# Relative-position attention on one core: single diagonal scores taken from the projection, and the value products of two steps issued together

## The chip, the cores and the metric

One core of one Trainium2 chip runs the whole program. The metric is the device time of one execution in microseconds (us). Before the change it is 2828.12 us, the median of 3 runs (2825.63 to 2830.33).

## The reference, cut to what matters

Two layers: attention with a relative-position term, a residual and a layer norm, then a mixture-of-experts layer. Only the attention is touched. Its shapes are batch 2, 2048 tokens, 16 heads of 16 channels.

```python
def _rel_shift(x):
    B, H, S, L = x.shape
    x = jnp.pad(x, ((0, 0), (0, 0), (0, 0), (1, 0)))
    x = x.reshape(B, H, L + 1, S)
    return x[:, :, 1:S + 1, :]
...
term1 = jnp.einsum('bhqd,bhkd->bhqk', Q, K)
term2 = jnp.einsum('bhqd,kd->bhqk', Q, r)
term3 = jnp.einsum('hd,bhkd->bhk', u, K)[:, :, None, :]
term4 = jnp.einsum('hd,kd->hk', v, r)[None, :, None, :]
scores = (term1 + term3 + _rel_shift(term2 + term4)) / jnp.sqrt(jnp.asarray(dk, dtype=x.dtype))
attn = jax.nn.softmax(scores, axis=-1)
out = jnp.einsum('bhqk,bhkd->bqhd', attn, V).reshape(B, S, H * dv)
```

The shift makes three kinds of scores. Below the diagonal the position term belongs to the query's own row, above it to another row, and on the single diagonal just over the main one (key = query + 1) it is zero, so that score is (query + u) times key alone. With the kernel's storage of queries one place later, that single diagonal lies on the diagonal of a 128x128 square.

## The kernel before

The program runs stage by stage: projection (`stage_project`), attention (`stage_attention`), output projection and norm, routing, experts, combination.

**Projection.** 16 steps (2 batches, 4 chunks of 512 tokens, 2 halves of the channels, `ht`). In a step TensorE makes queries, swapped queries and keys into `pq` (18 matmuls, line 220) and values into `pv` (12 matmuls, line 228). ScalarE writes the high halves of queries and keys into `stg` (lines 256, 258) once an earlier store has left the buffer (line 255), copies values (line 261), and with `high_x` and VectorE's `low_x` (line 282) prepares the next chunk. VectorE multiplies by the rotations (four operations, line 299) and makes low halves (lines 304, 307). GpSimd adds and subtracts (lines 330, 334). SyncE stores `stg` and `vst` to HBM (lines 178 to 190). `pq` has a half for each `ht`, so TensorE goes on with the next step once VectorE is done with the step before the current one (line 214).

**Attention.** 8 turns (batch x four heads) of 4 chunks of 512 queries: 32 chunks. For each chunk two things are computed. First the maxima of each query's scores, one chunk ahead: 80 tiles, five (`k` = 0 to 4) for each pair of head and 128 queries. Tiles 0 to 2 are 512 wide, tile 3 is 384 wide, and tile 4 is the diagonal square against three classes of queries (`LOW`, `HIGH`, `SUP`), 3 x 128 columns (line 543). VectorE reduces tiles 0 to 3 with `reduce_max` (line 765) and tile 4 with a masked reduction (line 769). They go through three PSUM banks (`mx_ps`, `NM` = 3): TensorE may fill a bank once VectorE has released the tile three places before (`take_bank`, line 580). Second, 18 score steps (`STEPS` = 18), each of two pairs of heads: TensorE makes 128 keys x 512 queries for two heads into `sc_ps` (lines 560, 563; the first two steps, `PARTS`, are the squares of `HIGH` and of `SUP`, line 568), ScalarE takes the exponential into `prob` or `joint` (line 709), and TensorE multiplies the values (`values`, line 572, eight matmul records, fp32, 32 columns of the array for each head) one step later. GpSimd keeps the wanted triangle or diagonal of the squares and adds the parts into the four diagonal steps (`join`, lines 807, 825, 835), and the value product of such a step waits for it (line 668).

TensorE's order is written out: in `turn` each step issues the scores of pair 0, some tiles, the scores of pair 1, some tiles, the values of the step before, some tiles. How many tiles, `pace` (line 642) derives from `WEIGHTS`; 82 entries (80 tiles, one transposition of the maxima, one of the output) are spread over a chunk, 4.86 for a full step. At the end of a chunk VectorE copies the accumulator to `summed` (line 783).

## Time and profile before

| | |
|---|---|
| median of 3 runs | 2828.12 us |
| the profiled execution | 2824.35 us, span 2822.4 us |
| TensorE matmul busy in the span | 2414.0 us (86%) |
| VectorE | 2018.8 us (72%) |
| ScalarE | 1454.8 us (52%) |
| GpSimd | 1004.2 us (36%) |
| reductions of the tiles, line 765 | 1240.6 us, 2048 of 651 ns |
| masked reductions, line 769 | 281.7 us, 512 of 550 ns |
| exponentials into `prob`, line 709 | 992.0 us, 1024 of 1021 ns |
| value products, line 575 | 546.1 us, 4096 records |

The projection ends near 160 us, the first tile of the maxima starts at 191.45 us, and the attention ends near 1905 us. The DMA engines are busy until about 260 us and nearly idle in the attention. Busy times of TensorE are the union of records whose ends overlap the next start; the spacing of starts is what a piece of work costs.

### The profile page before, as it was taken

The page shows a single profiled execution, that of the slowest core. Times are in us where ns is not written, and L with a number is a line of the kernel's source. Part 1 is how long each engine was busy: PE and PEld are TensorE (multiplying, and loading weights), DVE is VectorE, ACT ScalarE, POOL GpSimd, SP SyncE. Part 2 cuts the span into 40 slices and gives each one's busy share as a digit, 9 for nine tenths or more (in the row PEclk, how much of TensorE's full clock was granted, in tenths as well). Part 3 has the DMA queues.
Part 4 walks back from the last instruction along what each step waited for, and adds up shares of the span by engine and source line. Part 5 has one row for each costly group of instructions (what it writes and reads, how often), then busy time and mean ns, then how long its engine had stood idle before and what let it go on. Part 6 is the DMA issues. An engine that isn't in the chain of part 4 may idle for free. (4 is left out here: it accounts for less than half of the span.)

```text
span 2822.4 us, 58720 instructions
## 1 busy us (share of the span) xinstructions
PE 2414.0 (86%) x18056; PEld 1255.5 (44%) x18056; DVE 2018.8 (72%) x4416; ACT 1454.8 (52%) x1949; POOL 1004.2 (36%) x1279
## 2 busy tenths in 40 slices
PE   5739999999999999999999999988109999999950
PEld 2313343343433433433433433327108788888840
DVE  4539998998998998998998999926304544454446
ACT  3403666666666666766666766672104444444420
POOL 5613342332432432422423423332371433333026
PEclk9956999999999999999999999998559999999985
DMA  8996011011011011111111111002331211220124
GB/s 218 223 163 239 17 41 42 18 41 41 19 44 36 23 40 36 26 38 36 30 33 36 35 34 29 1 1 67 136 109 67 103 62 67 73 80 30 32 61 142
DMA packets 167838, 180.95 MB, mean 64 GB/s; under 512 B 26392, under 2 KB 150296, under 8 KB 167448
## 3 DMA queue, kind: packets, MB, share of 16 engines
q1 hardware_dynamic: 140360, 116.04, 16.4%
q10 hardware_dynamic: 16896, 29.63, 3.5%
q0 software_dynamic: 10320, 31.99, 3.3%
q8 instruction: 140, 2.29, 0.3%
q14 instruction: 122, 1.00, 0.1%
HBM read 115.32 MB, written 61.87 MB: 63 GB/s over the span
## 5 line engine op out<-in xcount | busy, mean ns | idle before, releaser
L765 DVE TENSOR_REDUCE part<-mx_ps 128x1 f32<-128x512 f32 (+1 forms) x2048 | 1240.6, 651 | 131.9 <-PE mx_ps L538 106.2
L709 ACT ACTIVATE prob<-sc_ps 128x1024 f32<-128x1024 f32 x1024 | 992.0, 1021 | 465.6 <-PE sc_ps L563 275.7
L538 PE MATMUL mx_ps<-kmax,qop 96*128 96x512 f16 (+3 forms) x2400 | 710.8, 349 | 49.8 <-DMA qop<-scratch_qs 45.8
L575 PE MATMUL acc<-prob,vals 128*32 128x512 f32 x4096 | 546.1, 605 | 5.9 <-POOL prob L835 5.9
L538 PEld LDWEIGHTS mx_ps<-kmax,qop 96*128 96x128 f16 x2400 | 209.7, 98 | 593.0 <-DVE part L765 330.7
L807 POOL TENSOR_SCALAR_AFFINE_SELECT prob<-prob 128x256 f32<-128x256 f32 x256 | 103.9, 406 | 1009.9 <-ACT prob L709 1009.9
L1337 PE MATMUL gu<-xh,half 128*128 128x256 f16 (+1 forms) x3744 | 397.4, 259 | 5.8 <-DVE xh L1431 5.8
L563 PE MATMUL sc_ps<-qop,kexp 97*128 97x512 f16 (+3 forms) x1280 | 360.3, 347 | 4.0 <-ACT joint L709 0.8
L1337 PEld LDWEIGHTS gu<-xh,half 128*128 128x128 f16 x3744 | 328.5, 98 | 46.6 <-issue 13.1
L1448 DVE SCALAR_TENSOR_TENSOR hid<-gu,ball,act_out 128x256 f32<-128x256 f32 (+1 forms) x312 | 140.4, 450 | 290.8 <-ACT act_out L1389 289.6
L560 PE MATMUL sc_ps<-qop,kexp 97*128 97x512 f16 (+3 forms) x1152 | 327.9, 348 | 4.6 <-ACT prob L709 4.1
L1389 ACT ACTIVATE act_out<-gu,ball 128x256 f32<-128x256 f32 (+1 forms) x312 | 139.5, 447 | 345.7 <-PE gu L1337 344.7
L769 DVE CUSTOM_DVE_ANT_0 masked<-mx_ps,mask 128x384 f32<-128x384 f32 x512 | 281.7, 550 | 22.6 <-PE mx_ps L543 22.3
L1349 PE MATMUL ye_ps<-half,hh 128*128 128x256 f16 x1632 | 226.1, 273 | 27.5 <-DVE hh L1453 26.6
L709 ACT ACTIVATE joint<-sc_ps 128x1024 f32<-128x1024 f32 x128 | 124.7, 1022 | 166.1 <-PE sc_ps L568 166.0
L835 POOL TENSOR_TENSOR prob<-prob,joint 128x256 f32<-128x256 f32 x256 | 185.4, 724 | 21.3
L1349 PEld LDWEIGHTS ye_ps<-half,hh 128*128 128x128 f16 x1632 | 148.1, 98 | 69.4 <-DVE hh L1453 32.1
L543 PE MATMUL mx_ps<-kmax,qop 96*128 96x128 f16 x1536 | 175.3, 224 | 2.0
L543 PEld LDWEIGHTS mx_ps<-kmax,qop 96*128 96x128 f16 x1536 | 112.7, 99 | 140.0 <-DVE part L765 116.8
L1418 POOL CAST half<-raw 128x256 f16<-128x256 f32 x168 | 61.9, 421 | 314.9 <-PE ye_ps L1349 307.3
L807 POOL TENSOR_SCALAR_AFFINE_SELECT joint<-joint 128x1024 f32<-128x1024 f32 x128 | 137.6, 1095 | 70.3 <-ACT joint L709 69.8
L825 POOL TENSOR_TENSOR joint<-joint 128x1024 f32<-128x1024 f32 x64 | 149.5, 2356 | 0.0
(146 smaller groups left out, 1934.7 us busy)
## 6 DMA issues: line engine op xcount, KB each, us to landing
qop<-scratch_qs SPq DMA_DIRECT2D x480, 64.0 KB, 2.3
raw<-in_w ACTq DMA_DIRECT2D x16, 1024.0 KB, 10.7
scratch_xs<-zero POOLq DMA_DIRECT2D x23, 512.0 KB, 13.2
xin<-scratch_xs SPq DMA_DIRECT2D x41, 256.0 KB, 2.7
scratch_qs<-stg SPq DMA_DIRECT2D x16, 512.0 KB, 6.8
scratch_vs<-vst SPq DMA_DIRECT2D x32, 256.0 KB, 7.6
raw<-in_wg ACTq DMA_DIRECT2D x8, 1024.0 KB, 5.3
scratch_ys<-yout SPq DMA_DIRECT2D x29, 256.0 KB, 2.2
```

The lines of the kernel that those rows point to most:

```text
L538: last = nc.tensor.matmul(bank[:, col:col + width], q(cls), kmax[0:NSPLIT, h, run[0] * P:run[0] * P + width], start=True, stop=True, skip_ ...
L543: last = nc.tensor.matmul(bank[:, n * P:(n + 1) * P], q(cls), kmax[0:NSPLIT, h, T * P:(T + 1) * P], start=(n == 0), stop=(n == 2), skip_gr ...
L560: last = nc.tensor.matmul(out[:, 0:split], k(t), q(HIGH, 0, split), start=True, stop=True, skip_group_check=True)
L563: last = nc.tensor.matmul(out[:, split:CH], k(t), q(LOW, split, CH), start=True, stop=True, skip_group_check=True)
L575: last = nc.tensor.matmul(acc[32 * h:32 * h + 32, :], vals[:, key_block(c, step), h, :], prob[:, (2 * step + h // 2) % NP, h % 2, :], star ...
L709: nc.scalar.activation(into, sc_ps[:, pair, :, :], ACT.Exp, scale=SCALE).then_inc(exped, 1)
L765: nc.vector.reduce_max(into, mx_ps[:, pos % NM, 0:width], AX).then_inc(slot_free, 1)
L769: nc.vector.tensor_tensor_reduce(out=masked[:, :], in0=mx_ps[:, pos % NM, 0:3 * P], in1=mask[:, :], scale=1.0, scalar=2 * NEG, op0=ALU.add ...
L807: return nc.gpsimd.affine_select(out=tile, in_=tile, pattern=blocks + [[-sign, P]], compare_op=op, fill=0.0, base=0, channel_multiplier=sign)
L835: nc.gpsimd.tensor_tensor(into, into, high[:, pair, :, cols], ALU.add).then_inc(joined, 1)
L1337: last = nc.tensor.matmul(gu[:, f % 4, n, 0:rows], wh[:, par, n, wp, at:at + P], xh[:, xp, ct, 0:rows], start=(ct == 0 and k == 0), stop=( ...
L1349: last = nc.tensor.matmul(y_ps[:, i, :], hh[:, f, hp, i * P:(i + 1) * P], wh[:, par, 2, wp, f * C:(f + 1) * C], start=(f == 0 and i == 0 a ...
```

## The change

- **Class `SUP` goes.** The copies of queries for it (6 DMAs a chunk, and 1 of the 3 small ones with the maxima) are not loaded. The diagonal tile of the maxima is 256 wide instead of 384, and the mask has two squares; for the first rows of a sequence it is another pair of squares, which also admits place 0.
- **The single diagonal comes from the projection.** ScalarE writes the biased queries in fp32 (`qu`), VectorE multiplies them with the keys one place on (`both`), TensorE sums over the 16 channels with four matmuls against a 0/1 matrix (`diagonal`, after the value matmuls of the same step), and VectorE copies the result to `sup`. In the attention GpSimd puts it among the parts of the maximum (`lone_maximum`), forms the difference to the maximum, ScalarE exponentiates 16 columns (`exp_lone`), and GpSimd spreads it over the diagonal of a square by a product with the identity.
- **One score step less a chunk**, 17 instead of 18.
- **Value products of two steps together**, in every second step, with 8 tiles of `prob` instead of 4; `WEIGHTS` places 10 behind a step without values and 22 behind one with them.
- `nmax` is rounded to fp16 first (`nmax_r`) and copied back to fp32; the transposition of the maxima waits for that.

```diff
+            def diagonal(st, ht):
+
+                pe.wait_ge(both_ready, st + 1)
+                for t in range(QT):
+                    at = t * (P // DK)
+                    last = nc.tensor.matmul(pq[:, ht, 2, at:at + P // DK], both[:, ht, t * P:(t + 1) * P], heads[:, :],
+                                            start=(t == 0), stop=(t == QT - 1), skip_group_check=True)
+                last.then_inc(sup_ready, 1)
...
                         last.then_inc(v_ready, 1)
+                        diagonal(st, ht)
...
-                        nc.scalar.activation(stg[:, ht, 0, :], pq[:, ht, 0, :], ACT.Identity, bias=bias[:, 0, ht:ht + 1]
+                        nc.scalar.activation(stg[:, ht, 0, :], pq[:, ht, 0, :], ACT.Identity, bias=bias[:, 0, ht:ht + 1])
+                        nc.scalar.activation(qu[:, ht, ch % 2, :], pq[:, ht, 0, :], ACT.Identity, bias=bias[:, 0, ht:ht + 1]
                                              ).then_inc(first_hi, 1)
...
+                        dve.wait_ge(sup_ready, st - 1 + 1)
+                        if ch == 0:
+                            nc.vector.memset(both[:, ht, 0:1], 0.0)
+                        else:
+                            nc.vector.tensor_tensor(both[:, ht, 0:1], pq[:, ht, 2, 0:1], qu[:, ht, (ch - 1) % 2, CH - 1:CH],
+                                                    ALU.mult)
+                        nc.vector.tensor_tensor(both[:, ht, 1:CH], pq[:, ht, 2, 1:CH], qu[:, ht, ch % 2, 0:CH - 1], ALU.mult
+                                                ).then_inc(both_ready, 1)
                         if ht == 0:
                             low_x(b * NCH + (ch + 1), (ch + 1) % 2)
+                        dve.wait_ge(sup_ready, st + 1)
+                        nc.vector.tensor_copy(
...
-        STEPS = KT + 2
-        PARTS = 2
-        KEPT = 2 * PARTS + 2 * QT
+        STEPS = KT + 1
+        PARTS = 1
+        KEPT = 4 + 2 * QT
...
-        NP = 4
+        NP = 8
...
-                    for n, cls in enumerate((LOW, HIGH, SUP)):
+                    for n, cls in enumerate((LOW, HIGH)):
...
-                WEIGHTS += 2 * [8 if t < STEPS else 4] + [10 if t <= PARTS else 16 if t < STEPS else 0]
+                WEIGHTS += 2 * [8 if t < STEPS else 4] + [10 if t <= PARTS or (t - PARTS) % 2 else 22 if t < STEPS else 0]
...
-                        if t == PARTS + 1:
+                        if t == PARTS + 2:
                             pe.wait_ge(evacuated, n + 2)
-                        if t > DIAG:
-                            pe.wait_ge(joined, (n * QT + (t - DIAG)) * 2 + 2)
-                        else:
-                            pe.wait_ge(exped, n * TILES + 2 * t + 2)
-                        if t > PARTS:
+                        if t > PARTS and (t - PARTS) % 2 == 0:
+                            if t > DIAG:
+                                pe.wait_ge(joined, (n * QT + (t - DIAG)) * 2 + 2)
+                            else:
+                                pe.wait_ge(exped, n * TILES + 2 * t + 2)
+                            values(c, t - 2)
                             values(c, t - 1)
...
-                        nc.vector.tensor_tensor_reduce(
-                            out=masked[:, :], in0=mx_ps[:, pos % NM, 0:3 * P], in1=mask[:, :], scale=1.0, scalar=2 * NEG,
+                        first = 2 * P if (c + off) % NCH == 0 and (k // 5) % QT == 0 else 0
+                        nc.vector.tensor_tensor_reduce(
+                            out=masked[:, :], in0=mx_ps[:, pos % NM, 0:2 * P], in1=mask[:, first:first + 2 * P], scale=1.0,
+                            scalar=2 * NEG,
                             op0=ALU.add, op1=ALU.max, accum_out=into).then_inc(slot_free, 1)
                     if entry == (1, NMAX - 1):
                         dve.wait_ge(slot_free, num + 1 + NM)
-                        nc.vector.tensor_reduce(nmax[:, :], part[:, :, :], AX, ALU.max, negate=True).then_inc(max_done, 1)
+                        dve.wait_ge(sup_in, n + 2)
+                        nc.vector.tensor_reduce(nmax_r[:, :], part[:, :, :], AX, ALU.max, negate=True).then_inc(max_done, 1)
+                        dve.wait_ge(max_done, n + 2)
+                        dve.wait_ge(lone_diff, n + 1)
+                        nc.vector.tensor_copy(nmax[:, :], nmax_r[:, :]).then_inc(rounded, 1)
```

The number of PSUM banks for the tiles (`NM` = 3) stays.

## Rows read from the trace of the kernel before

**Rows 1.** Busy time by stretch: start:end length, busy us and (instructions) per engine, PEclk, DMA share, GB/s.

```profile
700.00:800.00 100.00, 99.61 (x719) 39.70 (x716) 92.67 (x199) 67.75 (x72) 35.60 (x44) 1.00 0.11 27
...
1868.00:1902.00 34.00, 30.41 (x190) 6.86 (x190) 0.00 (x0) 28.96 (x30) 12.73 (x18) 1.00 0.00 1
```

**Rows 2.** Timeline, VectorE's copy at the end of two chunks: start us, length us, instruction.

```profile
774.82 0.69 DVE L783 COPY summed<-acc 128x512 f32<-128x512 f32 x1 [0.16 <-PE acc L575]
...
825.72 0.69 DVE L783 COPY summed<-acc 128x512 f32<-128x512 f32 x1 [0.16 <-PE acc L575]
```

**Rows 3.** Timeline of TensorE around value products in the middle of a chunk.

```profile
794.92 1.07 PE L575 MATMUL acc<-prob,vals 128*32 128x512 f32 x8
...
795.38 0.61 PE L575 MATMUL acc<-prob,vals 128*32 128x512 f32 x4
...
795.92 0.34 PE L538 MATMUL mx_ps<-kmax,qop 96*128 96x384 f16 x1
...
797.88 1.07 PE L575 MATMUL acc<-prob,vals 128*32 128x512 f32 x8
```

**Rows 4.** Timeline of a late step of the same chunk, TensorE and VectorE.

```profile
819.72 0.61 PE L538 MATMUL mx_ps<-kmax,qop 96*128 96x512 f16 x2
...
820.15 1.75 DVE L765 TENSOR_REDUCE part<-mx_ps 128x1 f32<-128x512 f32 x3 [0.27 <-PE mx_ps L538]
...
820.89 0.34 PE L543 MATMUL mx_ps<-kmax,qop 96*128 96x128 f16 x3
...
821.51 0.38 PE L538 MATMUL mx_ps<-kmax,qop 96*128 96x512 f16 x1
...
821.82 1.07 PE L575 MATMUL acc<-prob,vals 128*32 128x512 f32 x8
```

**Rows 5.** Timeline of VectorE: unhindered reductions of the tiles, and the maximum.

```profile
247.57 2.35 DVE L765 TENSOR_REDUCE part<-mx_ps 128x1 f32<-128x512 f32 x4
249.83 0.55 DVE L769 CUSTOM_DVE_ANT_0 masked<-mx_ps,mask 128x384 f32<-128x384 f32 x1
250.30 0.09 DVE L769 DVE_READ_ACCUMULATOR2_ANT part<- 128x1 f32 x1
...
809.18 0.24 DVE L774 TENSOR_REDUCE nmax<-part 128x16 f32<-128x80 f32 x1
...
819.18 0.69 DVE L765 TENSOR_REDUCE part<-mx_ps 128x1 f32<-128x512 f32 x1
```

**Rows 6.** Timeline of one diagonal step from exponential to value product.

```profile
820.88 1.94 ACT L709 ACTIVATE prob<-sc_ps 128x1024 f32<-128x1024 f32 x2 [1.00 <-PE sc_ps L563]
...
822.07 0.41 POOL L807 TENSOR_SCALAR_AFFINE_SELECT prob<-prob 128x256 f32<-128x256 f32 x1 [0.57 <-ACT prob L709]
...
823.73 0.73 POOL L835 TENSOR_TENSOR prob<-prob,joint 128x256 f32<-128x256 f32 x1
...
824.58 1.06 PE L575 MATMUL acc<-prob,vals 128*32 128x512 f32 x8
```

**Rows 7.** Busy time and the store wait of the projection.

```profile
20.00:160.00 140.00, 95.73 (x480) 49.11 (x480) 76.49 (x106) 54.29 (x88) 80.94 (x64) 0.87 0.99 220
...
ACT stg L256 <- DMA scratch_ks<-stg: 47.3, 14, 7.2
```

**Rows 8.** Timeline of the projection's steps, and small fp32 matmuls of the routing logits.

```profile
27.52 2.73 DVE L299 SCALAR_TENSOR_TENSOR prod<-pq,bias,rot 128x512 f32<-128x512 f32 x4 [6.11 <-PE pq L220]
28.63 4.05 PE L220 MATMUL pq<-xh_a,wh_a 128*128 128x512 f16 x18
30.83 0.68 DVE L307 TENSOR_TENSOR stg<-pq,stg 128x512 f16<-128x512 f32 x1
...
84.07 5.35 PE L220 MATMUL pq<-xh_a,wh_a 128*128 128x512 f16 x18 [5.27 <-DVE xh_a L282]
...
100.17 5.74 PE L220 MATMUL pq<-xh_a,wh_a 128*128 128x512 f16 x18 [4.25 <-DVE xh_a L282]
...
1955.36 1.85 PE L968 MATMUL l_ps<-rw,xnormT 128*128 128x8 f32 x16
```

More of the change, by code:

```diff
@@ L404, in stage_attention @@
         max_done = sem("b_max_done")
+        sup_in = sem("b_sup_in")
+        rounded = sem("b_rounded")
+        lone_in = sem("b_lone_in")
+        lone_diff = sem("b_lone_diff")
+        lone_exp = sem("b_lone_exp")
+        lone_set = sem("b_lone_set")
         own = sem("b_own")
-        NQDMA = 3 * 6 - 3
-        q_total = [NQDMA + (3 if c == 0 else 0) for c in range(NCH)]
+        q_total = [2 * 6] * NCH
         block = ctx.enter_context(nc.Block())
@@ L565, in score_tile @@
                     else:
-                        cls = HIGH if step == 0 else SUP
                         for n in range(QT):
-                            last = nc.tensor.matmul(out[:, n * P:(n + 1) * P], k(c * QT + n), q(cls, n * P, (n + 1) * P),
+                            last = nc.tensor.matmul(out[:, n * P:(n + 1) * P], k(c * QT + n), q(HIGH, n * P, (n + 1) * P),
                                                     start=(n == 0), stop=(n == QT - 1), skip_group_check=True)
@@ L808, in keep, with lone_maximum, join @@
                                                base=0, channel_multiplier=sign)
-            def join(c, n):
-                high, sup = joint[:, c % 2], joint[:, 1 - c % 2]
-                square = lambda t: t.rearrange("p j (q n) -> p j q n", n=P)
+            def lone_maximum(it, c, n):
+                own = sup[:, bass.ds(it, 1), c].rearrange("p a q h -> p h (a q)")
+                square = lambda t: t.rearrange("p (h q) -> p h q", q=QT)
+                pool.wait_ge(max_done, n)
+                pool.sem_inc(passed, 1)
+                nc.gpsimd.tensor_copy(part[:, :, 5].rearrange("p (h q) -> p h q", q=QT), own).then_inc(sup_in, 1)
+                pool.wait_ge(rounded, n + 1)
+                pool.wait_ge(lone_exp, n)
+                pool.sem_inc(passed, 1)
+                nc.gpsimd.tensor_tensor(square(diff[:, :]), square(nmax[:, :]), own, ALU.add).then_inc(lone_in, 1)
+                pool.wait_ge(lone_in, n + 1)
+                pool.sem_inc(passed, 1)
+                nc.gpsimd.tensor_scalar(diff[:, :], diff[:, :], -1000.0, None, ALU.max).then_inc(lone_diff, 1)
+            def join(it, c, n, more):
+                high, square = joint[:, c % 2], lambda t: t.rearrange("p j (q n) -> p j q n", n=P)
+                lonely = joint[:, 1 - c % 2]
+                each = lambda pair: lone[:, 2 * pair * QT:2 * (pair + 1) * QT].rearrange("p (j q) -> p j q", q=QT)
+                full = [P, 2, QT, P]
+                pool.wait_ge(lone_exp, n + 1)
+                pool.wait_ge(joined, n * QT * 2 + 2)
+                pool.sem_inc(passed, 1)
+                for pair in range(2):
+                    last = nc.gpsimd.tensor_tensor(square(lonely[:, pair]),
+                                                   ident[:, :].unsqueeze(1).unsqueeze(1).to_broadcast(full),
+                                                   each(pair).unsqueeze(3).to_broadcast(full), ALU.mult)
+                    last.then_inc(kept, 1)
                 for pair in range(2):
@@ L832, in join @@
                         pool.sem_inc(passed, 1)
-                        keep(into, -1, ALU.is_gt).then_inc(kept, 1)
+                        if c == 0 and k == 0:
+                            nc.gpsimd.affine_select(out=into, in_=into, pattern=[[0, 2], [P, P]], compare_op=ALU.is_ge, fill=0.0,
+                                                    base=0, channel_multiplier=-(P + 1)).then_inc(kept, 1)
+                        else:
+                            keep(into, -1, ALU.is_gt).then_inc(kept, 1)
                         pool.wait_ge(kept, n * KEPT + 4 + 2 * k + pair + 1)
                         nc.gpsimd.tensor_tensor(into, into, high[:, pair, :, cols], ALU.add).then_inc(joined, 1)
-            with pool.Fori(0, NIT) as it:
+            lone_maximum(0, 0, 0)
+            with pool.Fori(0, NIT - 1) as it:
                 for c in range(NCH):
-                    join(c, it * NCH + c)
+                    join(it, c, it * NCH + c, True)
+            for c in range(NCH):
+                join(NIT - 1, c, (NIT - 1) * NCH + c, c < NCH - 1)
             pool.wait_ge(zeros_out, 16 * zeros)
```

106 lines of the change are left out of this document (63 added, 43 removed).

## The prediction, made before the changed kernel was run

> **What bounds the kernel now.** I read the page first: TensorE is busy 86% and VectorE 72%, and the three largest groups (reductions, exponentials, tiles) all lie in the attention, so the question is what sets the pace there. The busy times of a stretch show TensorE at 99.6 of 100 us, at the full clock, with VectorE at 92.7 and ScalarE at 67.8 [rows 1]. The copy that ends a chunk gives the period: 50.90 us [rows 2]. In the trace 23 of the 29 full intervals have it; the others hold a pause where a turn begins, which I leave as it is.
>
> The timeline of a step tells what is in the period. Value products start at 794.92 and again at 797.88: 2.96 us a step [rows 3]. In that step TensorE works without a hole. VectorE does not: five tiles left to itself take it 2.73 us (four reductions in 249.83 - 247.57 = 2.26, the masked one 0.47) [rows 5]. So in the middle of a chunk TensorE is the bound. Near the end of a chunk it is something else. TensorE starts tile A at 819.72 [rows 4]; VectorE starts on it at 820.15, 0.43 later; a lone reduction of 512 takes 0.69 [rows 5], so bank A is free at 820.84; and the fourth tile starts at 820.89. It waited for the bank. The fifth starts at 821.51 (VectorE's second started 0.60 after the first: 820.75 + 0.69 + 0.05 = 821.49), and 0.31 later, one tile and the turn-over, the values start. They hold TensorE 1.0 us [rows 3], and the step is 3.10 long. **Three banks are therefore the second bound, 5% behind the first.** For N tiles between two value blocks that last V, counted from the first tile:
>
> period = 0.43 + (start of tile N-3 on VectorE after tile 1) + 0.69 + 0.05 + 0.31 + V.
>
> With N = 5 and V = 1.0 this is 3.08, the 3.10 seen.
>
> **The change part by part.** *Work taken from TensorE in a chunk.* One score step, 4 x 512 columns, at 0.22 us for 512 (a tile and the turn-over take 0.31, the turn-over 0.09 of it): -0.9. Sixteen tiles, 128 columns less each, 0.056: -0.9. Values: a block costs 0.09 to turn to and 1.0 to the next start, of which the second of its two passes starts after 0.46 and lasts 0.54 [rows 3]. The passes overlap by less only at the end, so two blocks together should take 3 x 0.46 + 0.54 = 1.92 instead of 2 x 1.0, and save one turn-over of 0.09: 0.17 a pair, 8 pairs, -1.4. The bounds of a pair are 1.8 (nothing left but four passes of 0.46) and 2.0 (no overlap). If TensorE kept the bound, a chunk would take 50.9 - 3.2 = 47.7.
>
> *Work taken from VectorE.* 0.47 for 384 columns; four reductions give the rate: 384 against 512 columns is 0.13 less, so 256 columns give 0.34. Five tiles take 2.60, 16 groups 2.1 less. The rounding adds a second small operation to the 0.24 of the maximum [rows 5], bounded by 0.1 and 0.4; 0.3.
>
> *What the pairing does.* The banks remain three. Put N = 10 and V = 1.92 into the formula. Tiles 1 to 10 are 512, 512, 512, 384, masked, twice; tile 7 starts on VectorE 2.60 + 0.60 = 3.20 after tile 1. Period = 0.43 + 3.20 + 0.69 + 0.05 + V. Before V the last tile is the masked one, 0.11 + 0.09 = 0.20 (not 0.31), and a block of scores (0.44) between tiles 9 and 10 adds up to 0.1: **6.6 us for two steps, against 5.9 now.** VectorE runs dry: its three tiles last 1.5 to 1.7 us, and from its release of a bank to its next start pass 0.05 + 0.2 + 1.92 + 0.43 = 2.6. It idles some 1.3 us at each of 8 blocks.
>
> I walked the chunk so, entry by entry in the order that `WEIGHTS` gives. The counts between blocks are 10, 11, 10, 10, 11, 10, 10, 10 = 82. First block of a chunk: the copy to `summed` (0.74 in all) stands ahead of the first reduction, the division of the output (0.75) takes the place of a tile, and three score steps lie in it: 7.6. Then 6.7, 6.6, 6.6. The fifth has 11 entries and ends on a 512: 7.2. The sixth holds the maximum and the rounding: 7.3.
>
> *The last two blocks* wait for GpSimd. The exponential of a diagonal step starts at 820.88 [rows 6], GpSimd's last addition ends at 824.46, and the values start at 824.58: 3.7 from exponential to values. Today one more step lies between them and hides it. Now the second step of a pair follows the previous values, its scores can start only behind four tiles (1.34, the fourth waits for its bank), the exponential 0.7 after the scores, then 3.65, then 1.92: 7.6, twice. Sum: 7.6 + 6.7 + 6.6 + 6.6 + 7.2 + 7.3 + 7.6 + 7.6 = 57.2. I take **57.0, 6.1 more than now.** It holds for 30 chunks: **+183**. The chunk before the last has 57 entries instead of 82 and the last none, so the removed step counts there: -2 each, -4.
>
> *The additions on GpSimd and ScalarE* in a chunk (two products of 128x1024, five small ones, one 16-column exponential) run where GpSimd is idle: it has 64% of the stretch free [rows 1], and its sum of parts must be ready by the 13th step only. Nothing; without that cover up to 5 us a chunk. SP issues 6 + 1 DMAs less; it is not late anywhere in the chunk: nothing.
>
> *Before the first chunk.* 21 masked reductions, 0.13 less each: -3. Twelve loads instead of 18 stand ahead of the first tile; at some 0.47 each, -3.
>
> *The projection.* Two steps take 100.17 - 84.07 = 16.10, 8.05 each [rows 8], and DMA is at 0.99 [rows 7]: ScalarE waits for stores 47.3 us in all, and TensorE works ahead by a step. Now TensorE, in order, waits in `diagonal` for `both_ready`, behind everything VectorE does in the same step; **the value and score matmuls of the next step are queued behind that wait, and the overlap of two steps is gone.** The chain of a step: matmuls 3.9 at full clock (18 of them in 28.63's row, to the next kind) or 5.2 (84.07's row); 0.2; VectorE's six operations 31.5 - 27.5 = 4.0; the product into `both`, as large as line 307's, 0.7, and a small one 0.1; a semaphore 0.1; four fp32 matmuls, two records each, 16 records in 1.7, so 0.9 [rows 8]. That is 9.9 or 11.2; I take 11.0, since TensorE stands still 3 to 4 us in each step and the cooler rows are the nearer ones. 15 steps x 2.95 = **+44**. Bounds: 0, if it all fits in the store waits, and 15 x 3.3 = +50.
>
> Sum: 183 - 4 - 6 + 44 = +217, on the profiled 2824.35: 3041. The median is 3.8 higher: 3045.
>
> **The rivals.** *A, faster: TensorE keeps the bound.* A chunk takes 47.7: 30 x -3.2 = -96, with -10 and +44: 2766. It needs VectorE never to hold a bank back. For it: VectorE needs only 2.60 x 16 + 3 = 45 us a chunk. Against it: the bank wait is there already with a block of half the length [rows 4].
>
> The Trainium skill, page TensorEngine Tiling (Array Packing), section Key Properties, states that changing the tiling mode drains TensorE. By that rule pairing halves the drains and the kernel is faster; the trace agrees that there is a turn-over, by the 0.09 and the end of the second pass [rows 3]. What it is worth is in rival A.
>
> *B: the projection's chain hides in the store waits*, the attention as forecast: 3001. For it, 99% DMA; against it, a chain of 9.9 at the least is longer than 8.05.
>
> *C: the diagonal blocks and the scores add nothing*, only the formula counts: the pairs are 6.4 to 6.9, the chunk 54.5: 30 x 3.6 = 108, 2970. The point is whether GpSimd's join ends before the tenth entry's bank is free.
>
> *D: it costs more*, because TensorE's clock falls in the attention when it stands still 1 us at a block. In the last chunk it was busy 30.4 of 34 us with gaps of that size and the clock stayed 1.00 [rows 1]. If three drops of 7 us a turn came, +80: 3125.
>
> *E: the change does not do what it says*, the pairs are split by waits and nothing is gained or lost in the attention: 2860.
>
> **How the numbers follow.** Forecast 0.55, A 0.06, B 0.12, C 0.18, D 0.05, E 0.04. The range takes in B and C and the bounds of the pair (8 x 0.1 x 30 = 24 us) and of the projection: 2955 to 3085; A, D and E are left out, 0.15. A measurement of this kernel tells about 0.2% from no change. Faster by more than that: 0.06. Within: 0.01. Slower: 0.93.
>
> **What would show it.** VectorE's copy at the end of a chunk every 57 us (A: 47.7, C: 54.5). VectorE idle 1.2 to 1.4 us before a reduction after each pair of values, released by a tile (line 538), eight times a chunk. Value records 16 in a row, 1.9 long. The last two pairs of a chunk released by GpSimd's addition. TensorE in the projection starting each step's 18 matmuls 11 us apart, idle before the four small ones, waiting for VectorE. What makes it wrong: VectorE's idle before a reduction under 0.5, or a join that ends before the banks do.

## The result, and the profile after

| | before | after |
|---|---|---|
| median | 2827.43 us (4 runs) | 3060.96 us (4 runs, 3054.88 to 3067.72) |
| ratio | | 1.0825, 95% interval 1.0801 to 1.085 |
| span of the profiled execution | 2822.4 us | 3053.1 us, +230.7 |

The change makes the kernel 8.2% slower; the forecast was 3045 us, range 2955 to 3085. The page of the kernel after, its line of engines and its groups (busy us, mean ns of one, idle time before them and what ended most of it):

```profile
PE 2453.1 (80%) x17160; PEld 1250.3 (41%) x17160; DVE 1942.0 (64%) x4498; ACT 1415.6 (46%) x1933; POOL 1071.0 (35%) x1371
...
L811 DVE TENSOR_REDUCE part<-mx_ps 128x1 f32<-128x512 f32 (+1 forms) x2048 | 1207.6, 649 | 303.4 <-PE mx_ps L578 302.0
L747 ACT ACTIVATE prob<-sc_ps 128x1024 f32<-128x1024 f32 x1024 | 999.9, 1023 | 756.6 <-PE sc_ps L603 469.7
...
L614 PE MATMUL acc<-prob,vals 128*32 128x512 f32 x4096 | 495.5, 602 | 55.9 <-POOL prob L918 55.9
```

The work did shrink: TensorE has 896 instructions less, VectorE 77 us less to do. (TensorE's busy time rose all the same, from 2414.0 to 2453.1 us: in the projection its matmuls run for longer at the lower clock, see below.) But VectorE stood idle 303 us in front of its reductions, nearly all of it waiting for tiles (132 before, 106 of it for tiles), and the value products waited 55.9 us for GpSimd (5.9 before). Line 811 is the old 765, 614 the old 575, 918 the old 835.

Where the 230.7 us are, from the starts of the first tile and of the first, the 30th and the 32nd (last) copy to `summed`:

| stretch | before | after | measured | forecast |
|---|---|---|---|---|
| to the first tile | 191.4 | 250.7 | +59.3 | +41.0 |
| first tile to first copy | 113.5 | 117.2 | +3.8 | +3.1 |
| 29 intervals of a chunk | 1509.7 | 1665.2 | +155.6 | +176.9 |
| the last two chunks | 89.5 | 101.3 | +11.7 | -4 |
| behind | 918.3 | 918.7 | +0.3 | 0 |

(The forecast's 30 chunks of +6.1 are the one before the first copy, less 3 of masked reductions, and 29 x 6.1 = 176.9.)

**The chunk.** Timeline of VectorE, two copies at the end of a chunk, 56.77 us apart (50.90 before [rows 2]); and busy times of a stretch, as in [rows 1]:

```profile
885.10 0.69 DVE L835 COPY summed<-acc 128x512 f32<-128x512 f32 x1 [1.91 <-PE acc L614]
...
941.87 0.69 DVE L835 COPY summed<-acc 128x512 f32<-128x512 f32 x1 [1.91 <-PE acc L614]
```

```profile
896.00:996.00 100.00, 89.58 (x590) 33.58 (x588) 78.80 (x181) 58.13 (x62) 28.76 (x43) 1.00 0.12 29
```

TensorE fell from 99.6 to 89.6 of 100 us and VectorE from 92.7 to 78.8, at the full clock: neither is now the bound by its own work. The value products of this chunk, timeline of TensorE:

```profile
883.11 1.92 PE L614 MATMUL acc<-prob,vals 128*32 128x512 f32 x16 [0.74 <-POOL prob L918]
890.60 1.92 PE L614 MATMUL acc<-prob,vals 128*32 128x512 f32 x16
897.45 1.93 PE L614 MATMUL acc<-prob,vals 128*32 128x512 f32 x16
...
917.65 1.92 PE L614 MATMUL acc<-prob,vals 128*32 128x512 f32 x16
924.76 1.92 PE L614 MATMUL acc<-prob,vals 128*32 128x512 f32 x16
932.32 1.92 PE L614 MATMUL acc<-prob,vals 128*32 128x512 f32 x16 [0.92 <-POOL prob L918]
939.88 1.92 PE L614 MATMUL acc<-prob,vals 128*32 128x512 f32 x16 [0.74 <-POOL prob L918]
```

Two of the nine, at 903.95 and 910.50, are left out here. The differences are the eight blocks: 7.49, 6.85, 6.50, 6.55, 7.15, 7.11, 7.56, 7.56. The forecast had 7.6, 6.7, 6.6, 6.6, 7.2, 7.3, 7.6, 7.6. One of them from inside, timeline of TensorE and VectorE:

```profile
899.30 0.82 PE L578 MATMUL mx_ps<-kmax,qop 96*128 96x512 f16 x3
899.73 2.35 DVE L811 TENSOR_REDUCE part<-mx_ps 128x1 f32<-128x512 f32 x4 [1.16 <-PE mx_ps L578]
...
903.95 1.92 PE L614 MATMUL acc<-prob,vals 128*32 128x512 f32 x16
...
905.80 0.39 PE L578 MATMUL mx_ps<-kmax,qop 96*128 96x512 f16 x1
```

The first tile behind a pair starts at 899.30, VectorE takes it up 0.43 later after standing idle 1.16, the values start 4.65 after the first tile (formula: 0.43 + 3.20 + 0.69 + 0.05 + 0.20 = 4.57) and hold TensorE 1.85. And one of the last two blocks, ScalarE and GpSimd:

```profile
928.68 3.99 ACT L747 ACTIVATE prob<-sc_ps 128x1024 f32<-128x1024 f32 x4 [2.50 <-PE sc_ps L603]
...
931.54 0.73 POOL L918 TENSOR_TENSOR prob<-prob,joint 128x256 f32<-128x256 f32 x1
```

From the exponential (928.68) to the values (932.32, above) 3.64 us, close to the 3.70 before the change [rows 6], but now with no other step in between: TensorE waits 0.92 for GpSimd's addition.

**The projection.** Timeline of TensorE over two steps, then the wait in a window of the stage, then busy times of the stage and of two short stretches of a step:

```profile
94.94 6.42 PE L239 MATMUL pq<-xh_a,wh_a 128*128 128x512 f16 x18
...
106.16 1.50 PE L220 MATMUL pq<-heads,both_a 128*128 128x8 f32 x8 [3.49 <-DVE both_a L338]
107.51 6.96 PE L239 MATMUL pq<-xh_a,wh_a 128*128 128x512 f16 x18
```

```profile
PE pq L220 <- DVE both_a L338: 55.1, 16, 3.5
```

```profile
20.00:210.00 190.00, 136.84 (x581) 72.97 (x582) 83.00 (x144) 60.08 (x98) 78.90 (x60) 0.78 0.73 153
...
108.00:110.00 2.00, 2.00 (x6) 0.64 (x5) 0.00 (x0) 0.00 (x0) 1.36 (x2) 0.50 0.67 215
...
114.00:116.00 2.00, 1.77 (x15) 1.17 (x12) 1.50 (x3) 1.50 (x3) 0.00 (x0) 1.00 1.14 153
```

Each of the 16 steps has TensorE standing still some 3.4 us (55.1 / 16, at most 3.5) in front of the four small matmuls, eight records (line 220), waiting for VectorE's product (line 338), and the next 18 start only behind them. Over the stage a step takes (206.45 - 21.44) / 15 = 12.33 us instead of 8.05 [rows 8], the granted clock is 0.78 instead of 0.87 and the DMA share 0.73 instead of 0.99 [rows 7]. The clock is not 0.78 anywhere: it is 0.50 for most of the 18 matmuls behind each stand, and 1.00 again from the values on.

### The profile page after: what moved, and what is told of

It is laid out like the page before. It is cut to its first block and busy times, and to the rows that moved or that the text cites. A ratio compares the mean times of both kernels' runs of the same rounds, so it can differ in the third digit from the quotient of the medians.

```text
span 3053.1 us, 56777 instructions
## 1 busy us (share of the span) xinstructions
PE 2453.1 (80%) x17160; PEld 1250.3 (41%) x17160; DVE 1942.0 (64%) x4498; ACT 1415.6 (46%) x1933; POOL 1071.0 (35%) x1371
## 5 line engine op out<-in xcount | busy, mean ns | idle before, releaser
L811 DVE TENSOR_REDUCE part<-mx_ps 128x1 f32<-128x512 f32 (+1 forms) x2048 | 1207.6, 649 | 303.4 <-PE mx_ps L578 302.0
L578 PE MATMUL mx_ps<-kmax,qop 96*128 96x512 f16 (+3 forms) x2400 | 685.7, 351 | 153.1 <-DVE part L811 89.9
L614 PE MATMUL acc<-prob,vals 128*32 128x512 f32 x4096 | 495.5, 602 | 55.9 <-POOL prob L918 55.9
L578 PEld LDWEIGHTS mx_ps<-kmax,qop 96*128 96x128 f16 x2400 | 202.2, 97 | 710.6 <-DVE part L811 389.6
L1423 PEld LDWEIGHTS gu<-xh,half 128*128 128x128 f16 x3744 | 328.9, 98 | 46.9 <-issue 13.1
L600 PE MATMUL sc_ps<-qop,kexp 97*128 97x512 f16 (+3 forms) x1152 | 328.6, 350 | 15.3 <-issue 13.1
L874 POOL TENSOR_TENSOR diff<-nmax,sup 128x16 f32<-128x16 f32 x32 | 7.3, 227 | 911.5 <-DVE nmax L826 911.5
L816 DVE CUSTOM_DVE_ANT_0 masked<-mx_ps,mask 128x256 f32<-128x256 f32 x512 | 211.4, 413 | 41.9 <-PE mx_ps L583 41.9
L614 PEld LDWEIGHTS acc<-prob,vals 128*32 128x32 f32 x4096 | 107.2, 109 | 254.4 <-issue 166.8
L583 PE MATMUL mx_ps<-kmax,qop 96*128 96x128 f16 x1024 | 145.5, 224 | 16.6 <-DVE part L811 14.6
L603 PEld LDWEIGHTS sc_ps<-qop,kexp 97*128 97x128 f16 x1280 | 113.3, 97 | 72.3 <-issue 20.7
```

Source lines behind the costliest of these rows:

```text
L578: last = nc.tensor.matmul(bank[:, col:col + width], q(cls), kmax[0:NSPLIT, h, run[0] * P:run[0] * P + width], start=True, stop=True, skip_ ...
L583: last = nc.tensor.matmul(bank[:, n * P:(n + 1) * P], q(cls), kmax[0:NSPLIT, h, T * P:(T + 1) * P], start=(n == 0), stop=(n == 1), skip_gr ...
L600: last = nc.tensor.matmul(out[:, 0:split], k(t), q(HIGH, 0, split), start=True, stop=True, skip_group_check=True)
L603: last = nc.tensor.matmul(out[:, split:CH], k(t), q(LOW, split, CH), start=True, stop=True, skip_group_check=True)
L614: last = nc.tensor.matmul(acc[32 * h:32 * h + 32, :], vals[:, key_block(c, step), h, :], prob[:, (2 * step + h // 2) % NP, h % 2, :], star ...
L811: nc.vector.reduce_max(into, mx_ps[:, pos % NM, 0:width], AX).then_inc(slot_free, 1)
```

## The experiments

**My theory:** in the attention a block between value products is as long as three banks make it, `period = 0.43 + ... + V`, so a longer V costs what VectorE idles; the last two blocks are set by GpSimd's join; the projection loses the overlap of steps because its small matmuls sit in TensorE's queue ahead of the next step. **Rivals:** the added work (GpSimd, ScalarE, rounding) costs the time; the mode turns and TensorE's work set the chunk, so that unpaired values would be slower still; the whole loss in the chunk is the join's; the projection pays for its additional work, not for its order.

### Unpair the values

```diff
-                WEIGHTS += 2 * [8 if t < STEPS else 4] + [10 if t <= PARTS or (t - PARTS) % 2 else 22 if t < STEPS else 0]
+                WEIGHTS += 2 * [8 if t < STEPS else 4] + [10 if t <= PARTS else 16 if t < STEPS else 0]
...
-                        if t > PARTS and (t - PARTS) % 2 == 0:
...
-                            values(c, t - 2)
+                        if t > PARTS:
                             values(c, t - 1)
```

> The changed kernel with the value products one step at a time again and the old spacing of tiles; everything else of the change stays. Bank theory (three banks cannot feed VectorE through a value block of 1.86 us): with blocks of 1.0 us the bank bound of a step with 5.1 tiles is about 3.05 us, TensorE's own work 2.85 to 2.95; the chunk falls from 56.8 to 49.8 us (49.1 to 50.4), 0.5 to 1.8 below the kernel before, the last chunk from 44.3 to about 38.5, and VectorE's single long idles of 1.3 us are gone; total 3061 - 30 x 7 - 6 = 2845 (2825 to 2865). Rival, GpSimd and VectorE theory (the work added there, not the pairing, is what costs): the chunk stays above 55 us and the total above 3000. Either way the projection is not touched: the first tile of the maxima starts near 250.7 us.

Measured: 2900.99 us (5 runs), ratio to the kernel before 1.0257 (1.0243 to 1.0272); the chunk 51.44, the first tile at 251.9. So the pairing costs 56.76 - 51.44 = 5.3 us a chunk and 160 us in all, although it saves TensorE work. What is left over the kernel before is 0.54 a chunk. But I had expected a chunk of 49.8 and a total of 2845, and both missed: the 1.8 us of removed TensorE work are not gained. The steps tell why, below (experiment with both edits, where the chunk is the same).

### Move the small matmuls behind the next step's

```diff
+                        if (ch, ht) != (0, 0):
+                            diagonal(st - 1, 1 - ht)
...
-                        diagonal(st, ht)
+                        if (ch, ht) == (NCH - 1, CT - 1):
+                            diagonal(st, ht)
```

The first call stands between the 18 matmuls of `pq` and the 12 of `pv` of the next step.

> The changed kernel, but in the projection TensorE issues the four small diagonal matmuls of a step behind the 18 score matmuls of the next step (the last step of a batch excepted), so that it doesn't stand still in front of them. Queue theory (TensorE's wait for VectorE ahead of the next step's matmuls costs): the step falls from 12.3 to 8.3 to 9 us, the first tile of the maxima starts at 195 to 205 us instead of 250.7, total 3061 - 50 = 3011 (3000 to 3020); ScalarE waits for stores again. Rival, work theory (the extra operations of ScalarE and VectorE in the projection cost, about 0.6 + 0.9 us on a chain of a step): the step stays above 11 us and the total above 3045. The chunk stays at 56.8 us.

Measured: 3006.55 us (4 runs), 1.0644 (1.0629 to 1.066); the first tile at 200.4 instead of 250.7. Timeline of TensorE, the wait that is back, and the stage:

```profile
102.78 4.05 PE L239 MATMUL pq<-xh_a,wh_a 128*128 128x512 f16 x18
106.66 0.95 PE L220 MATMUL pq<-heads,both_a 128*128 128x8 f32 x8
```

```profile
ACT stg L280 <- DMA scratch_ks<-stg: 42.9, 12, 5.3
```

```profile
20.00:170.00 150.00, 115.02 (x608) 68.92 (x608) 89.44 (x156) 63.51 (x104) 83.18 (x64) 0.85 0.98 205
```

The same matmuls, products and copies in another order cost 50 us less (3 of the other 4 are in the chunk before the last, below); in this step the small ones start 3.88 behind the start of the 18, without a wait, and the stage is bound by its stores again (DMA 0.98; ScalarE waits 42.9 us for them, 47.3 before). The place in the queue was the cause. How much the work itself costs is not resolved: the first tile starts 9.0 us later than in the profile before, but the three other profiles with the old projection (runs below: two banks, pairs alone and a table in the kernel before) have it at 199.4, 197.9 and 198.9, and the three with the moved matmuls at 198.7 to 200.9. So it is between nothing and 9 us; and the 59 us of the whole projection are 51 to 59 by the same four profiles.

### Both

> Both edits together: value products one step at a time and the diagonal matmuls behind the next step's. If the two costs are independent the savings add: 3061 - 215 - 50 = 2796 (2775 to 2815), about 1.1% below the kernel before (2827): what is left of the change is one score step and 128 columns a diagonal tile less, for a projection that is hardly longer. If the score step and the columns are worth nothing once the bank bound holds, it ends between 2825 and 2850.

Measured: 2847.8 us (6 runs), 1.0075 (1.0063 to 1.0088). The two savings add (160 and 54 us), so they are separate causes. The rest, 21 us over the kernel before, is mostly 0.54 in each of 30 chunks and 7 us to the first tile (of which the projections above leave open how much is the change's). Here is its usual step, TensorE and VectorE:

```profile
799.99 1.06 PE L617 MATMUL acc<-prob,vals 128*32 128x512 f32 x8
...
801.41 1.75 DVE L813 TENSOR_REDUCE part<-mx_ps 128x1 f32<-128x512 f32 x3 [0.40 <-PE mx_ps L581]
...
803.07 1.07 PE L617 MATMUL acc<-prob,vals 128*32 128x512 f32 x8
```

3.08 to 3.09, with VectorE idle 0.40 before the first reduction: the bank bound with V = 1.0, for which the formula gives 3.08. Before the change only some steps had it [rows 4], others the 2.96 of TensorE's work [rows 3]. With 17 steps instead of 18 the same 82 entries fall on fewer blocks, 5 and sometimes 6 each (a block of 6 takes 3.69), and most blocks have the longer bound (two of five entries take 2.99, seven in a row 3.09). **Taking a step away took none of the tiles with it.**

### Pair only ahead of the diagonal steps

```diff
-                        if t > PARTS and (t - PARTS) % 2 == 0:
-                            if t > DIAG:
-                                pe.wait_ge(joined, (n * QT + (t - DIAG)) * 2 + 2)
-                            else:
-                                pe.wait_ge(exped, n * TILES + 2 * t + 2)
+                        if t > DIAG:
+                            pe.wait_ge(joined, (n * QT + (t - DIAG)) * 2 + 2)
+                            values(c, t - 1)
+                        elif t > PARTS and (t - PARTS) % 2 == 0:
+                            pe.wait_ge(exped, n * TILES + 2 * t + 2)
```

`WEIGHTS` places 16 behind each single one.

> The changed kernel with pairs only up to the 13th step and single value products for the four diagonal steps (spacing 16 there). Join theory (the last two blocks of a chunk end on GpSimd's addition, 7.56 us each): these four steps take 3.1 each, 12.4 instead of 15.1, and the chunk 53.5 to 54.5; total about 3061 - 30 x 2.6 = 2983. Rival (the blocks are long by the banks alone): the last four steps take 13.2, as two pairs at 6.6, or the chunk stays above 55.5. The first six blocks keep 6.5 to 7.5 us.

Measured: 2951.81 us (1 run), chunk 53.46. Timeline of TensorE, the four single products of the diagonal steps:

```profile
896.06 1.06 PE L614 MATMUL acc<-prob,vals 128*32 128x512 f32 x8
899.76 1.07 PE L614 MATMUL acc<-prob,vals 128*32 128x512 f32 x8
902.85 1.07 PE L614 MATMUL acc<-prob,vals 128*32 128x512 f32 x8
905.55 1.07 PE L614 MATMUL acc<-prob,vals 128*32 128x512 f32 x8
```

No product waits for GpSimd any more, and these steps take 3.70, 3.09 and 2.70, the first two the bank bound with 6 and 5 tiles. Counted from the second product of the sixth pair, the four diagonal steps take 12.5 us instead of 15.1: 2.6 of the 3.3 us that the chunk gains (56.76 to 53.46). Another 0.65 lies in the fifth block, which now has 10 tiles instead of 11 (6.50 for 7.15); the others stay within 0.1. So about half of the pairing's 5.3 us sits in the diagonal steps. That half is not the join alone: TensorE's waits for GpSimd there are 0.92 and 0.74 us, and unpairing also takes the longer bank wait away. This edit doesn't separate the two.

### Two banks instead of three

`NM = 2` in the changed kernel, and in the kernel before.

> The changed kernel with two PSUM banks for the tiles instead of three (NM = 2), nothing else. Bank theory: each block of value products can be covered by one tile less, so the first six blocks of a chunk take one VectorE interval (0.52 us) more each, and in the last two the scores start one release later (0.6): chunk 56.8 + 3.2 + 1.2 = 61 (60 to 62), total near 3190. Rival (what limits is the length of TensorE's and GpSimd's chains, the banks are enough): 56.8 to 57.5, total under 3080.

> The kernel before with two banks instead of three. There TensorE is busy 99.6% and most steps take 2.96 us. Bank theory with the formula of the prediction (period = 0.43 + start of tile N-2 + 0.74 + 0.31 + 1.0 with two banks, N = 5: 3.4 to 3.7 us a step): chunk 59 (57 to 61), total near 3065. If the kernel before were bound by TensorE with much room in the banks, the chunk would stay below 52.

Measured: 3283.65 us and 3124.53 us (1 run each), chunks of 63.07 and 60.0 us. This is the plainest evidence that banks matter: a kernel of which TensorE seemed the bound (99.6 of 100 us) loses 9.1 us a chunk when a bank goes. For the changed kernel the chunk lies outside the 60 to 62 expected, for the kernel before inside 57 to 61; both totals are more above the forecast than the chunks explain, as the stretch from the first tile to the first copy is 20 and 22 us longer too. A step of the kernel before with two banks:

```profile
896.81 1.06 PE L575 MATMUL acc<-prob,vals 128*32 128x512 f32 x8
...
898.34 0.56 DVE L769 CUSTOM_DVE_ANT_0 masked<-mx_ps,mask 128x384 f32<-128x384 f32 x1 [0.76 <-PE mx_ps L543]
...
900.43 1.06 PE L575 MATMUL acc<-prob,vals 128*32 128x512 f32 x8
```

In the changed kernel five blocks became 0.84 to 0.92 longer and the sixth 0.72, where the formula with one bank less gave 0.52, and the join's two 0.6. The formula counts one wait at the end of a block; with two banks VectorE also idles between tiles inside it. It holds for three banks, and not further.

### Two tiles between the values of a pair

```diff
                             values(c, t - 2)
+                            ahead = min(len(seq), SLOTS * sum(WEIGHTS[:3 * t]) // sum(WEIGHTS), done[0] + 2)
+                            while more and done[0] < ahead:
+                                emit(it, c, n, done[0], seq[done[0]], last)
+                                done[0] += 1
                             values(c, t - 1)
```

> The changed kernel, but with two tiles of the maxima put between the two value products of a pair; waits and places stay those of the pair. It costs TensorE a turn-over more and gives VectorE work in the middle of the block. Bank theory: VectorE's idle of 1.3 us a block falls to some 0.7; the inner blocks take 6.0 instead of 6.5, the last two, which end on GpSimd, 8.2 instead of 7.56: chunk 55.0 (54 to 56), total near 3010. Rival (waiting for two steps' exponentials at once is what costs): 56.8 or more, with all blocks 0.6 longer: 61.

Measured: 2983.99 us (1 run), chunk 54.27. Timeline of one pair:

```profile
872.59 1.07 PE L614 MATMUL acc<-prob,vals 128*32 128x512 f32 x8
...
874.01 1.29 DVE L815 TENSOR_REDUCE part<-mx_ps 128x1 f32<-128x512 f32 x2 [0.30 <-PE mx_ps L578]
874.12 1.06 PE L614 MATMUL acc<-prob,vals 128*32 128x512 f32 x8
...
875.54 1.16 DVE L815 TENSOR_REDUCE part<-mx_ps 128x1 f32<-128x512 f32 x2 [0.24 <-PE mx_ps L578]
```

The same products in the same steps, one more turn-over for TensorE, and VectorE's idle time falls from 1.16 and more to 0.30 + 0.24; the third and fourth blocks, 6.50 and 6.55, fall to 6.11 and 6.27. The last two take 7.28 instead of 7.56, where I had expected 8.2. So in the inner blocks it is the unbroken length of the pair that costs, not the number of products or their place in the steps.

### The pairs alone, on the kernel before

The kernel before with paired values and six tiles of `prob` (the zeros buffer halved to make room).

```diff
-        NP = 4
+        NP = 6
...
+                        if t > PARTS and (t - PARTS) % 2 == 0:
...
+                            values(c, t - 2)
```

> The kernel before with the pairing of value products alone: value products of two steps together, six tiles of prob (the room for eight isn't there) and the spacing weights of the changed kernel; the buffer of zeros is half as large, with twice the DMAs, before the first chunk. All 18 score steps, the 384-wide diagonal tile and the old projection stay. Bank theory: two steps with 10 tiles take 0.43 + 3.33 + 0.74 + 0.2 + 1.86 = 6.6, with the 0.13 longer masked reduction, the chunk 57.5 to 59 us instead of 50.9; total 2830 + 30 x 7.3 = 3050 (3020 to 3075). Rival (pairing costs only together with the other parts of the change): chunk below 54, total below 2930.

Measured: 3005.86 us (4 runs), 1.063 (1.0611 to 1.065), chunk 56.37: both below the ranges that I expected (57.5 to 59, 3020 to 3075), and far from the rival's. Its blocks (from value product to value product 9.67, 6.55, 6.37, 6.09, 6.75, 7.03, 6.96, 6.96) show what I had set too high: the extra score step costs 2.2 in the first block (9.67 against 7.49), but all the others are shorter than in the changed kernel, since the 82 entries are dealt over one step more, and the last two wait for GpSimd only 0.19 and 0.43. Pairing, with the spacing weights that go with it, costs 5.5 us a chunk with none of the rest of the change, and its 179 us are the bulk of the loss. (The sentence on the dealing is argued from the counts and wasn't tried by itself.)

### Tiles by a table

On the version with both edits, the counts of tiles come from a table instead of `WEIGHTS`, so that each value product stands behind the third 512-wide tile of a group and five entries lie between products:

```diff
-            WEIGHTS = []
-            for t in range(1, STEPS + 1):
-                WEIGHTS += 2 * [8 if t < STEPS else 4] + [10 if t <= PARTS else 16 if t < STEPS else 0]
+            AT_VALUES = [3, 9] + list(range(14, 60, 5)) + [65, 70, 75, 80]
+            DUE = {(1, 1): 1, (1, 2): 1, (1, 3): 2, (2, 1): 3}
+            for t, at in enumerate(AT_VALUES, 2):
+                DUE[t, 2] = at
+                DUE[t, 3] = at + 2
+                DUE[t + 1, 1] = at + 4
```

> Single value products and the deferred diagonal matmuls (the third run of the first series, 2848 us), with the tiles spaced by a table instead of weights: value products always come behind the third 512-wide tile of a group, so that VectorE has the three longest tiles in stock when TensorE turns to the values (1.8 us instead of 1.4). Bank theory: a step falls from 3.09 to TensorE's own 2.93, the chunk from 51.4 to 50.2 (49.5 to 50.8), total 2848 - 30 x 1.2 = 2812 (2795 to 2830), level with or below the kernel before. Rival (which tiles are in stock doesn't matter, only their number): the chunk stays at 51.4 and the total at 2848.

Measured: 2809.56 us (6 runs), **0.992 of the kernel before (0.9906 to 0.9933)**, chunk 50.23. It is faster than both kernels: 0.8% below the one before, whose median in the same series is 2831.4. TensorE and VectorE in a step, and the stretch's busy times:

```profile
782.56 1.06 PE L617 MATMUL acc<-prob,vals 128*32 128x512 f32 x8
783.56 0.34 PE L581 MATMUL mx_ps<-kmax,qop 96*128 96x384 f16 x1
...
785.52 1.06 PE L617 MATMUL acc<-prob,vals 128*32 128x512 f32 x8
```

```profile
896.00:996.00 100.00, 98.04 (x663) 36.27 (x661) 89.68 (x204) 66.06 (x70) 40.07 (x50) 1.00 0.10 21
```

The step is 2.96, TensorE's work: the tiles behind a product are now a 384 and a masked one, whose reductions are short, so the banks come back in time. The number of tiles isn't the reason: the steps of 3.09 above have the same five tiles in other places.

And the same kind of table on the kernel before, with its 18 steps:

> The kernel before with nothing but the table that spaces the tiles so that value products come behind the third 512-wide tile. It tells how much of the aligned version's lead is the spacing and how much the score step and the narrower diagonal tile. If the spacing is all: chunk 50.2, and without the longer projection 2800. If the removed score step is worth its TensorE time where nothing else binds: chunk 50.9 to 51.2, no faster than the kernel before (2820 to 2840), since the step stands in the first block, which has 6 tiles in two steps.

Measured: 2889.01 us (5 runs), 1.0216 (1.0197 to 1.0234), chunk 52.26: slower than either of the two cases that I had named (2800, and 2820 to 2840). Nearly all inner steps are 2.96 here too; but the first block, with three score steps, takes 6.88 against 4.90 with the step removed. The difference of 1.98 is one step of ScalarE, whose two exponentials take 1.94 [rows 6]. So neither half of the good version paid alone: removing the step (and 128 columns of the masked tile) with the old spacing gives 51.44 a chunk, a spacing of this kind without the removal 52.26, both together 50.23, against 50.90. Only this one table was tried with 18 steps; another could place the entries of the first block better. (The pauses at a turn's start are also longer here, 59.3 to 61.3 us for the interval, and are part of the 2889.)

## Why the prediction was right or wrong

- **The bound by three banks: right, and it is what the change ran into.** The blocks came within 0.2 us of the walk. Pulling the pair apart, unpairing it and taking a bank away each moved the time in the direction of the formula. For two banks its size was wrong (0.52 for 0.84 to 0.92). The chunk came out at 56.76 for 57.0.
- **The pair of products: 1.92 predicted, 1.86 measured**, within the bounds. Two separate blocks would be 2.0 and one turn-over of 0.09, so a pair saves TensorE 0.23 us. The Trainium skill, page TensorEngine Tiling (Array Packing), section Key Properties, says that a change of the tiling mode drains the engine. The trace agrees that a change costs something: the turn-over is 0.09 of the 0.23 us, the rest is what two blocks in a row take less than 2 x 1.0. TensorE's saving is 8 x 0.23 = 1.8 us a chunk. It was paid back with VectorE's 1.16 us and more at each pair.
- **VectorE idle 1.2 to 1.4 us at each pair: right for five of eight** (1.16 to 1.36, with 1.16 in the block shown); at the last three of a chunk it is 1.55, 2.27 and 1.91; the last two have the join's wait in them. The Trainium skill, page Perfetto Trace Analysis, section Optimization Strategy, says that a gap which repeats steadily on the engine that should be saturated can mean too little SBUF or PSUM for the next tile. The trace agrees: the gap comes at each pair, and with two banks it grows from these 1.16 to 1.36 us to 1.49 to 1.65 at the first five pairs of the changed kernel.
- **The join sets the last two blocks: right**, 7.56 each for 7.6, released by GpSimd's addition. With single products there, no product waits for it and the diagonal steps take 2.6 less.
- **Additions on GpSimd and ScalarE cost nothing: right as far as a chunk shows.** The chunk without pairs is 0.54 longer than before, and its steps are explained by banks alone.
- **The projection: mechanism right, size too small.** The chain of a step, put at 11.0, measured 12.33, outside its bounds of 9.9 and 11.2, and the first tile came 59 us later for the 41 forecast. The step that the forecast compared it with, 8.05, is 7.91 over the whole stage: the 18 matmuls of the last step start 66 us later (206.45 for 140.31) where 44 were forecast, and the stretch from there to the first tile is 6.8 shorter (44.3 for 51.1) where 3 were. Two terms were low: the 18 matmuls, put at 5.2, run 6.42 and 6.96 in the rows above, and the small ones, put at 0.9, up to 1.50. The granted clock alternates between its two levels, 1.2 GHz (0.50) behind each stand of 3.5 us and 2.4 GHz (1.00) from the values on. The row that I took 5.2 from lies across a change of level (the clock is 0.50 from 84 to 86 us, 0.82 in the next two and 1.00 behind), and I read it as the price of the lower one.
- **Chunk before the last and last chunk: wrong.** Forecast -2 each ("so the removed step counts there"), measured +7.9 and +3.9. *The last chunk* has no tiles, but pairs hurt there all the same. Timeline of TensorE and ScalarE:

```profile
2110.13 1.92 PE L614 MATMUL acc<-prob,vals 128*32 128x512 f32 x16
2111.99 1.04 PE L603 MATMUL sc_ps<-qop,kexp 97*128 97x512 f16 x4
2112.63 3.77 ACT L747 ACTIVATE prob<-sc_ps 128x1024 f32<-128x1024 f32 x4 [1.26 <-PE sc_ps L603]
```

ScalarE is the bound there, and two buffers of scores don't last it over 1.86 us of values: it idles 1.26 at each pair, so two steps take 3.77 + 1.26 = 5.03 us; and the last two pairs wait 1.02 and 3.22 us for the join. Unpaired, the last chunk takes 37.94 instead of 44.25. In *the chunk before the last* `pace` spreads its 57 entries against the same 82, so the first blocks are as long as in any chunk, and two of the last wait for the join; with the same attention the version with moved small matmuls has 53.91 there, 4.7 more than before. The other 3.1 us are the clock; in the profiled execution of the changed kernel:

```profile
2070.00:2075.00 5.00, 3.88 (x19) 1.10 (x23) 0.62 (x3) 2.86 (x3) 2.02 (x6) 0.77 0.01 3
```

```profile
2072.85 3.51 PE L614 MATMUL acc<-prob,vals 128*32 128x512 f32 x16
```

A pair takes 3.51 instead of 1.92 after TensorE had stood still 1.61 and 0.68 us.

- **The pauses at a turn's start: left as they are in the forecast, and they shrank**, from 33.4 to 20.0 us over the six (the sum of what the six longer intervals have over 50.90 and 56.76). TensorE's stands there are shorter: 4.70, 2.60, 2.83, 4.10, 2.79 and 2.46 us, 19.5 in all, in the kernel before; 2.34, 2.19, 2.07, 2.01, 1.92 and 2.56, 13.1 in all, after. And the clock is at half behind four of the six for 24 us before, behind five of the six for 17 us after. Timeline of TensorE and a window of 3 us at the first turn start, before and then after, and at the fifth, after:

```profile
462.27 1.03 PE L568 MATMUL sc_ps<-qop,kexp 97*128 97x128 f16 x8 [4.70 <-issue]
```

```profile
463.00:466.00 3.00, 3.00 (x17) 1.81 (x16) 1.65 (x3) 2.05 (x2) 1.29 (x2) 0.50 0.39 91
```

```profile
540.49 0.60 PE L600 MATMUL sc_ps<-qop,kexp 97*128 97x512 f16 x2 [2.34 <-issue]
```

```profile
541.00:544.00 3.00, 2.71 (x17) 1.34 (x15) 2.27 (x5) 2.58 (x3) 3.00 (x3) 1.00 0.59 142
```

```profile
1461.41 0.79 PE L600 MATMUL sc_ps<-qop,kexp 97*128 97x512 f16 x2 [1.92 <-issue]
```

```profile
1462.00:1465.00 3.00, 3.00 (x10) 1.28 (x9) 1.75 (x3) 2.05 (x2) 3.00 (x3) 0.50 0.56 143
```

The length of a stand alone doesn't tell whether the clock falls: it fell behind 1.92 us and stayed at 1.00 behind 2.34, and in the kernel before it stayed at 1.00 behind 2.60 and 2.46. Why the stands are shorter stays open, but the other profiles rule two reasons out. It isn't the six loads less: the three versions without pairs have them less too and stand still 18.3 to 21.3 us over the six, and the pairs alone, with all the loads, 12.8. Nor is it a longer chunk to load in: the kernel before with two banks (60.0) has 20.8. The short stands go with pairs up to the end of a chunk; with single products in the diagonal steps it is 17.4.

The shorter pauses (13) and 56.76 for 57.0 (7) put the 29 intervals 21 us below the forecast, against 18 too little for the projection and 16 for the last two chunks: the total is closer than its parts.

- **The rivals.** A (a chunk of 47.7, faster) fell: no version came near it, and where TensorE does keep the bound the chunk is 50.23. B (projection hidden) fell with 59 us, but its state exists: with the order changed 9 us or less remain. C (a chunk of 54.5, no join) fell: the diagonal blocks wait for GpSimd. Its number is near what single diagonal products give, 53.46. D (the clock falls in the attention) fell too: the clock is 1.00 in the stretch shown, so it isn't lowered by the idle time at the pairs of a full chunk. It falls for 3.4 us behind five of the six turn starts, as it does for 3.4 to 6.8 us behind four of them in the kernel before, and twice near the end, which cost 3.1 us. E (no effect in the attention) fell.

## What to carry to other kernels

Where a producer fills a few buffers and then turns to something else, count how long the buffered work lasts the consumer and compare it with the longest block of the producer: a block that lengthens past it costs idle time on both engines, even when it saves the producer work. Removing a step frees time only if the work dealt out over the steps still fits each one; look again at the spacing after any such removal. And before a small operation goes into an in-order queue, ask what it waits for and what stands behind it: placed behind the next step's 18 matmuls it cost 9 us or less, placed ahead of them 50 us more.

## What the runs showed of the hardware

- TensorE at 99.6% busy hid a bank bound a few per cent behind it (2.96 and 3.08 a step): with one bank less its chunk is 18% longer.
- The granted clock fell to half behind stands of 3.5 us in each step of the projection. At the turn starts of the attention it fell behind 4.70, 4.10, 2.83 and 2.79 us, but not behind 2.60 and 2.46, in the kernel before, and behind 1.92 to 2.19 and 2.56, but not behind 2.34, in the changed one; and it stayed at 1.00 in full chunks with stands of about a microsecond. The forecast had the price of the lower level in the projection too low (5.2 us for the 18 matmuls that took 6.42 and 6.96).
- The stages behind the attention, which no edit touched, took 916 to 921 us in ten of the twelve profiled executions, but 957 in that of the unpaired version and 935 with both edits; the medians, not these spans, carry the comparisons.
